# Gated attention and quantised feed-forward: weight maxima split in two and moved, keys' copies exchanged with exponentials

## The edit

`weight_scales` is cut in two. Its first part (the wait for the weights and the maxima of the six blocks of w_gate and w_up) moves from the pass of tile 0, behind the row maximum of tile 2, to the pass of tile 1, behind the row maximum of tile 3 and `take_zT`. The rest (the maxima of w_down, the scales and their inverses, which release GpSimd) becomes `weight_scales_down` and runs in the pass of tile 2, behind x1 of that tile. On ScalarE `take_ksT` of batches 2 and 3 runs ahead of the exponentials of tiles 3 and 5 instead of behind them. No instruction is added or removed.

```diff
--- before.py
+++ after.py
@@ -660,10 +660,10 @@
                     rsqrt_guess("f", (b - 1) * TPB, b * TPB, b)
                 if i == 0:
                     take_ksT(1)
+                if i in (1, 3):
+                    take_ksT((i + 3) // 2)
                 if i + 2 < NT:
                     softmax_exp("a", i + 2)
-                if i in (1, 3):
-                    take_ksT((i + 3) // 2)
             rsqrt_guess("f", NT - TPB, NT, NB)
 
             act.wait_ge(wT_psum, 1)
@@ -1379,6 +1379,8 @@
                 dve.wait_ge(pool_step, 3)
                 dve.tensor_reduce(wmax[:, 0:6], wf[:, 0:6 * P].rearrange("p (k m) -> p k m", k=6), X, ALU.max,
                                   apply_absolute_value=True)
+
+            def weight_scales_down():
                 link(dve.tensor_reduce(wmax[:, 6:7], wf[:, wsl(6)], X, ALU.max, apply_absolute_value=True))
                 link(dve.tensor_scalar(wsc[:, :], wmax[:, :], 1.0 / QMAX, None, ALU.mult))
                 dve.reciprocal(winv[:, :], wsc[:, :]).then_inc(wscale_ready, 1)
@@ -1415,10 +1417,10 @@
                 b, t = divmod(i, TPB)
                 if i + 2 < NT:
                     row_max("a", i + 2)
-                if i == 0:
-                    weight_scales()
                 if i in (1, 3):
                     take_zT("a", ROWS_A, (i + 3) // 2)
+                if i == 1:
+                    weight_scales()
                 dve.wait_ge(exp_ready["a"], i + 1)
                 recip = mark(dve.reciprocal(rsum["a"][:, i:i + 1], psum_p["a"][:, i:i + 1]))
                 if t == 1 and b >= 1:
@@ -1428,6 +1430,8 @@
                 dve.wait_ge(attn_ready["a"], i + 1)
                 dve.scalar_tensor_tensor(x1[:, i, :], bank[4 + i % 2][:, 0:P], gsum[:, i:i + 1], x0[:, i, :],
                                          ALU.mult, ALU.add).then_inc(x1_ready, 1)
+                if i == 2:
+                    weight_scales_down()
                 if t == 1:
                     dve.wait_ge(x1_ready, i + 1)
                     stats("f", lambda t: x1[:, t, :], b * TPB, (b + 1) * TPB)
```

## The program it belongs to

```python
def _layernorm(x, axis=-1, eps=1e-05):
    m = jnp.mean(x, axis=axis, keepdims=True)
    v = jnp.var(x, axis=axis, keepdims=True)
    return (x - m) / jnp.sqrt(v + eps)
...
    def _L0_xattn_ref(q, k, v, scale_factor, dropout_p):
        b, s, d = q.shape
        step = s // 4
        scale = q[:, ::step].reshape(b, -1)
        qk = jnp.einsum('bsd,btd->bst', q, k)
        scaled_qk = qk * scale[:, None, :]
        softmax_qk = jax.nn.softmax(scaled_qk, axis=-1)
        return jnp.einsum('bst,btv->bsv', softmax_qk, v)

    def _L0_ffn_ref(x, clip_x, clip_down, w_gate, w_up, w_down):
...
        def _weight_fake_quant(w):
            scale = jnp.max(jnp.abs(w), axis=1, keepdims=True) / QMAX
            return jnp.clip(_ste_round(w / scale), -QMAX - 1.0, QMAX) * scale
        xq = _act_fake_quant(x, clip_x[0])
        gate = jnp.einsum('bsh,ih->bsi', xq, _weight_fake_quant(w_gate))
        up = jnp.einsum('bsh,ih->bsi', xq, _weight_fake_quant(w_up))
        h = _act_fake_quant(jax.nn.silu(gate) * up, clip_down[0])
        return jnp.einsum('bsi,hi->bsh', h, _weight_fake_quant(w_down))
...
    x = x + jnp.tanh(g_xattn[0]) * _L0_xattn_ref(_layernorm(x, axis=-1), ctx_1024, ctx_1024, L0_xattn_scale_factor, L0_xattn_dropout_p)
    x = x + jnp.tanh(g_ffn[0]) * _L0_ffn_ref(_layernorm(x, axis=-1), L0_ffn_clip_x, L0_ffn_clip_down, L0_ffn_w_gate, L0_ffn_w_up, L0_ffn_w_down)
    x = x + jnp.tanh(g_xattn[1]) * _L1_xattn_ref(_layernorm(x, axis=-1), ctx_1024, ...)
    x = x + jnp.tanh(g_ffn[1]) * _L1_ffn_ref(_layernorm(x, axis=-1), ...)
    return x
```

## Baseline

| | |
|---|---|
| time, median of 3 runs | 187.48 us (186.34 to 188.14) |
| time of the profiled execution | 186.05 us |
| its span | 184.3 us |
| PE busy | 153.1 us (83%) |
| DVE busy | 133.1 us (72%) |
| ACT busy | 88.9 us (48%) |
| POOL busy | 84.6 us (46%) |
| mean granted TensorE clock | 0.954 |

### Profiler output for the unedited kernel

How to read it: one execution, slowest core, us unless ns; L and a number is a source line. 1 busy time by engine, 2 the same in 40 slices (tenths; PEclk the granted TensorE clock), 3 DMA queues, 4 the chain that set the end, 5 groups by cost and what they waited for, 6 DMA issues and landing times.

```text
span 184.3 us, 2971 instructions
## 1 busy us (share of the span) xinstructions
PE 153.1 (83%) x899; PEld 121.5 (66%) x899; DVE 133.1 (72%) x477; ACT 88.9 (48%) x229; POOL 84.6 (46%) x110
## 2 busy tenths in 40 slices
PE   0589699746459888989999888999999999999970
PEld 0336486622156655867888767799898797898860
DVE  3756876577978998828667999958488786664362
ACT  4334566365723225653662532334566776685210
POOL 2180672604924310101334324058858888867423
PEclk9999999995756999999999999999999999999996
DMA  4999990000330000000012210003343662233844
GB/s 106 301 311 359 359 311 9 2 0 0 114 114 0 7 0 0 0 0 7 25 57 59 60 28 0 0 20 55 41 133 36 158 150 25 22 28 32 141 114 114
DMA packets 17086, 15.19 MB, mean 82 GB/s; under 512 B 1868, under 2 KB 14688, under 8 KB 16944
## 3 DMA queue, kind: packets, MB, share of 16 engines
q1 hardware_dynamic: 14208, 13.31, 23.5%
q0 software_dynamic: 2864, 1.71, 7.9%
HBM read 12.03 MB, written 3.21 MB: 83 GB/s over the span
## 4 chain that ended last, share of the span: by engine, by line
PE 52%; DVE 25%; issue 7%; DMA 5%; ACT 5%; POOL 3%; POOLq 0%; SPq 0%; DVEq 0%; ACTq 0%
PE bank L883 6%; PE bank L1238 6%; PE bank L854 5%; PE bank L1202 4%; PE bank L1208 4%; PE bank L1203 4%; PE bank L907 3%; PE bank L1096 3%; POOL both_rows L580 3%; PE bank L860 3%; PE bank L1153 3%; DMA both_rows<-x,idx_s 2%; DVE h L1469 2%; DVE oh L1694 2%; PE bank L1215 2%
## 5 line engine op out<-in xcount | busy, mean ns | idle before, releaser
L580 POOL DMA_INDIRECT both_rows<-x,idx_s x14 | 22.4, 1599 | 4.7 <-issue 4.0
L1816 DVE TENSOR_TENSOR room<-bank,probsT 128x320 f32<-128x320 f32 x32 | 15.5, 489 | 12.1 <-ACT probsT L822 11.9
L1202 PE MATMUL bank<-xhl,whl 128*128 128x320 f32 x64 | 22.0, 352 | 1.0 <-ACT xhl L777 0.7
L822 ACT ACTIVATE probsT<-bank 128x320 f32<-128x320 f32 x32 | 13.9, 438 | 17.2 <-PE bank L1208 17.2
L1203 PE MATMUL bank<-xhl,whl 128*128 128x320 f32 x64 | 19.2, 308 | 0.0
L860 PE MATMUL bank<-c 128*128 128x256 f32 x56 | 15.9, 434 | 0.0
L559 POOL DMA_INDIRECT keys<-z_rows,idx_g x11 | 11.3, 1024 | 9.8 <-DVE ws L1728 6.8
L1208 PE MATMUL bank<-xhl,whl 128*128 128x320 f32 x64 | 14.5, 311 | 0.0
L1202 PEld LDWEIGHTS bank<-xhl,whl 128*128 128x128 f32 x64 | 12.0, 188 | 2.7 <-ACT xhl L777 1.0
L860 PEld LDWEIGHTS bank<-c 128*128 128x128 f32 x56 | 11.5, 216 | 1.6
L1203 PEld LDWEIGHTS bank<-xhl,whl 128*128 128x128 f32 x64 | 12.1, 188 | 0.4
(11 more groups left out here) (287 smaller groups left out, 393.5 us busy)
## 6 DMA issues: line engine op xcount, KB each, us to landing
w<-w_T SPq DMA_DIRECT2D x8, 512.0 KB, 3.6
w<-w_T SPq DMA_DIRECT2D x8, 256.0 KB, 8.3
keysT<-ctx_T SPq DMA_DIRECT2D x1, 1024.0 KB, 7.2
keys<-ctx_keys SPq DMA_DIRECT2D x1, 768.0 KB, 6.8
both_rows<-zero SPq DMA_DIRECT2D x8, 64.0 KB, 6.3
both_rows<-x_wt SPq DMA_DIRECT2D x4, 128.0 KB, 1.8
z_rows<-z_a SPq DMA_DIRECT2D x4, 128.0 KB, 2.0
tqc<-both_rows SPq DMA_DIRECT2D x1, 512.0 KB, 4.6
```

Of the source, the lines that this page charges most:

```text
L580: pool.indirect_dma_start(both_rows, bass.IndirectOffsetOnAxis(ap=idx, axis=0), rows, None, bounds_check=2 * TOK - 1, oob_is_err=False, co ...
L822: act.activation(silu[:, n % 2, :], bank[2 * (n % 2)][:, 0:CAP], ACT.Silu).then_inc(silu_e, 1)
L1202: pe.matmul(dst, whl[:, e % 2, 0, cols], xhl[:, e % 2, 0, :], start=True, stop=False)
L1816: dve.tensor_tensor(he[:, e % 2, c, :], bank[2 * (n % 2) + 1][:, 0:CAP], silu[:, n % 2, :], ALU.mult)\
```

## Measured

New time over old: 0.9898, so faster.

| | before | after |
|---|---|---|
| median of the timed runs | 186.55 us (186.02 to 189.03, 12 runs) | 184.89 us (183.91 to 187.48, 12 runs) |
| ratio after / before, 95% interval | | 0.9898 [0.9872, 0.9925] |
| span of the profiled execution | 184.3 us | 183.3 us |

By the ratio the kernel became 1.02% faster, which is 1.9 us of 186.55 (1.4 to 2.4 by the interval); the two medians differ by 1.66 us, since the ratio leaves out the slow executions (more than 1.5% above the fastest of their kernel) and the medians of the table do not.

A forecast was written before the change was run, and what follows sets the result against it. The prediction took VectorE's late row maxima, held by the weight maxima, to bound the first attention's ring. It carried 1.2 us to the stage's end, with GpSimd's price absorbed: 187.5 - 1.2 = 186.3 us, range 185.2 to 187.5.

The forecast's parts named there:

- a start of 187.48 us: Whole kernel: the time before the change from which the forecast was counted down, written as 187.5 us in its sum.
- a gain of 1.2 us: First attention: time carried to the end of the stage, after the row maximum of tile 4 came 1.15 us earlier.
- where the wait lay: First attention: VectorE's weight work, 17.70 to 19.50, delays tile 3's row maximum; scores of tile 4 would start 1.36 us earlier.
- the step from there to the end of the stage: VectorE's 0.94 us reduction before x1 of tile 1 limits tile 4's row maximum to 1.15 us earlier; 1.2 us carried.
- the second exchange moves within slack: ScalarE: copying the last keys before the exponential of tile 5 moves both within slack, with no term in the sum.
- the second part of the maxima: VectorE: about 0.9 us of work fills the 0.85 us wait for the scores of tile 5, costing about 0.1 us.
- GpSimd's price is taken up: First pair normalised about 4 us later; VectorE stalls about 0.7 us, absorbed by x1 of tile 7's 1.34 us wait.
- The slower outcome that the prediction named: Late GpSimd delays the third pair and slows VectorE by over 1.2 us: about 188.2 us; slower by over 1% 0.07.
- the rest keeps the gain: Behind the first attention one dependent chain runs on, so the 1.2 us gain should stay to the kernel's end.

## Review

### Why the prediction was right in direction and too small

**The main cause.** The first attention is a ring: TensorE makes the scores of a tile and turns its probabilities, VectorE takes the row maxima, ScalarE the exponentials and copies. In it TensorE lost time in front of two of its steps: the scores of tile 4, which came 1.98 us behind the turning of the probabilities of tile 2, and the scores of tile 6, 0.75 us behind that of tile 4. Where nothing holds TensorE, such a step follows 0.44 us behind, as after the change. Moving VectorE's weight maxima and exchanging ScalarE's copies and exponentials took both waits away: 1.54 + 0.31 = 1.85 of the 1.89 us that the stage became shorter (19.46 to 17.57 us, from the row maximum of tile 2 to x1 of tile 7). The stretch of TensorE between the turnings of tiles 2 and 6 fell from 11.57 us, 10.04 of them busy, to 9.69 us, all of them busy. The whole kernel fell by the same amount within its interval: ratio 0.9898 [0.9872, 0.9925], 1.9 us of 186.55.

The forecast was a start of 187.48 us less a gain of 1.2 us, and both terms were off. The start was 0.93 us too high, which is the larger part of the miss in the time. The gain was 0.69 us too small in the stage: the prediction let VectorE cap it and put the second exchange at nothing.

**Right: where the wait lay.** The prediction said that VectorE's 1.80 us of weight work held the row maximum of tile 3, that the exponential behind it held the keys' copy, and that this copy held TensorE. It put the scores of tile 4 at 1.36 us earlier. They came 1.54 us earlier. Its 20.75 us for them fits the end of the turning record before (20.13 + 0.60 = 20.73); they start 0.44 us behind its start and not 0.60, which is the 0.16 to 0.18 us between the two.

**Wrong: the step from there to the end of the stage.** The prediction then let VectorE cap the gain. It put the row maximum of tile 4 at 22.1 instead of 23.25, 1.15 us earlier, and carried 1.2 us. The rows before that this is counted from:

```profile
17.09 0.69 DVE L1374 TENSOR_REDUCE nmax_a<-bank 128x1 f32<-128x512 f32 x1 [1.32 <-PE bank L883]
...
23.25 0.69 DVE L1374 TENSOR_REDUCE nmax_a<-bank 128x1 f32<-128x512 f32 x1 [0.45 <-PE bank L883]
```

Two things failed:

- The term was mis-sized. The row maximum of tile 4 started 4.54 us behind that of tile 2, where the estimate had 5.0 (22.1 - 17.09) and the kernel before 6.16; it gained 1.62 us. The prediction does not give the working of 22.1. The durations of VectorE's instructions between the two row maxima after the change add up to 4.78 us with the first maximum, 0.24 more than the 4.54 that passed, so adding durations explains about half of the 0.47 us; the rest stays open. The longer instructions follow each other faster than their durations say: the maximum of tile 3 lasts 0.68 us (19.42) and the row copy behind it starts at 20.02, 0.60 later; the 0.94 us reduction at 20.35 is followed by the reciprocal at 21.21, 0.86 later. The Trainium skill, page "Perfetto Trace Analysis", section "Optimizing Scalar/DVE Operations", says that the write acknowledgement of an operation overlaps with the next instruction. The trace agrees that two instructions overlap, by 0.08 us each time; that it is the acknowledgement, no run shows.
- VectorE was not the engine that capped the gain; TensorE was. With the 0.94 us reduction cut to 0.19 the stage took 17.58 us, not shorter, and VectorE waited 0.68 us for TensorE instead. With the reduction done twice, 0.86 us more, it took 17.96 us, 0.39 longer. The row maximum of tile 4 came 4.54 us behind that of tile 2 with the short reduction too: the scores set it. So VectorE had almost no room to spare, but TensorE's 9.69 us were the floor.

**Wrong: "the second exchange moves within slack".** With the second exchange alone put back (the exponential of tile 5 ahead of the copy of the last keys) the stage took 17.92 us, 0.35 longer. The prediction gave this exchange no term and did not ask whether TensorE waited for that copy. It did, for about 0.3 us.

The two terms make up the miss of the stage: with VectorE's move alone it took 17.93 us, 1.53 less than before and not 1.2; the second exchange adds 0.36. The first exchange (the copy of the keys of batch 2 ahead of the exponential of tile 3) adds nothing beside VectorE's move: 17.57 us with it put back alone. Each of these stage times is from one trace. ScalarE's exchanges without VectorE's move gave 18.22 us, 1.24 less, because they open the same wait from the other side.

**Right: the second part of the maxima.** The maxima of w_down and the scales behind them, 0.9 us, were to fill the 0.85 us that VectorE waited for the scores of tile 5, at a cost of about 0.1. The row maximum of tile 5 now starts at 24.98, and those scores end at 24.94 (23.92 + 1.02).

**Right: GpSimd's price is taken up.** GpSimd's quantisation ran from 25.07 to 31.70, 6.6 us. VectorE waited 0.57 us for the first normalised pair (0.7 was expected), and x1 of tile 7 still waited 0.79 us for TensorE. The slower outcome that the prediction named, a third pair normalised late, did not come: GpSimd began that pair at 34.98, 16.82 us behind the row maximum of tile 2, where before it was 35.24 - 17.09 = 18.15. A price that was not forecast is in the same place. A 128x1 multiplication on VectorE that takes 0.16 us took 1.02 (the timeline after):

```profile
28.52 1.12 POOL L466 TENSOR_SCALAR h<-x_wt 128x1120 f32<-128x1120 f32 x1
...
28.62 1.02 DVE L1429 TENSOR_TENSOR gsum<-rsum_a,tg 128x1 f32<-128x1 f32 x1
```

It ended at 29.64, with GpSimd's instruction (28.52 + 1.12). The Trainium skill, page "SBUF — State Buffer", section "SBUF: two separate sides", says that a VectorE operation with two SBUF inputs and a GpSimd operation that reads SBUF exclude each other on a shared pair of ports; this row agrees. In the traces of five of the other changed kernels such a multiplication, begun inside the same GpSimd instruction, took 0.65 to 1.04 us and ended within 0.02 us of it. Here it cost nothing: the next row maximum started at 30.11, just behind the end of its scores (29.05 + 1.02 = 30.07).

**Right, as far as it shows: the rest keeps the gain.** 145.85 us from x1 of tile 7 to the end before, 145.74 after. The other traces have 145.54 to 146.61 us there, so this is known to about 1 us only.

**Wrong: the start, and with it the range.** 186.3 us was counted down from 187.48, the median of the three runs before; twelve runs before have 186.55. That is 0.93 us of the 1.4 by which 186.3 exceeds 184.89. The rest is gain that the sum lacked: 0.46 us by the medians (1.66 against 1.2), 0.7 by the ratio and by the stage's traces. From 186.55 the same sum gives 185.35 us, and a range as wide would have held the measured time, so that the range was missed is mostly the start's doing.

### What to carry to other kernels

In a ring of engines, find the idle time of the engine that has the most work per round, and in front of which steps it lies. In this case that idle time was what the reordering brought, and the floor was the engine's own work, 9.69 us in the stretch, however far the others moved. Count each wait from start to start: the profile's idle column gave 1.53 us where 1.85 went. Two changes that shorten the same wait do not add up (1.53 and 1.24 us alone, 1.89 together), so price each wait once. On VectorE take start-to-start distances from the trace too; the durations of the larger instructions were too long by about 0.08 us each here. And take the start of a forecast from more than three executions: here three gave 0.9 us too much, half of the effect.

### What the runs showed of the hardware

The first part of the stage, which the change does not touch, took 1.07 us longer in the profile after than before. Eight multiplications of the values of tile 0 with their loads, before:

```profile
14.93 0.97 PEld L907 LDWEIGHTS bank<-keys,probsT 128*128 128x128 f32 x8 [0.48 <-ACT probsT L648]
14.93 1.16 PE L907 MATMUL bank<-keys,probsT 128*128 128x128 f32 x8 [0.25 <-ACT probsT L648]
```

and after:

```profile
15.35 1.62 PEld L907 LDWEIGHTS bank<-keys,probsT 128*128 128x128 f32 x8 [0.23 <-ACT probsT L648]
15.35 1.81 PE L907 MATMUL bank<-keys,probsT 128*128 128x128 f32 x8
```

The same loads took 1.62 us instead of 0.97, while the granted clock stands at 1.00 of full speed in both stretches, so that column does not show this. In both traces TensorE was slow before that (two scores in 3.75 us at 8.7, against 1.02 us for one later) and quick afterwards; only the moment at which it became quick differed. The trace of the kernel with the copy of the last keys put back behind the exponential of tile 5 has it late too (its row maximum of tile 2 starts at 18.42), the five other changed kernels start that maximum at 17.13 to 17.25. All of them run the same instructions up to there, so it is hardly the kernel that decides. What does, and whether it is the clock, was not tried. It shifts a single trace by about 1 us, more than half of the effect studied here.
